# Query feature map in unsplit float32 on row and column tiles, and a straight-line attention loop

### Which function is being tuned?

```python
q = heads(query, Wq, bq, Sq)                                         # 32 batches, 100 queries, 16 heads of 32
k = heads(key, Wk, bk, Sk)                                           # 361 keys
v = heads(value, Wv, bv, Sk)
q_prime = jax.nn.relu(jnp.einsum('bhnd,fd->bhnf', q, Wqf))           # Wqf: 64 features x 32
k_prime = jax.nn.relu(jnp.einsum('bhnd,fd->bhnf', k, Wkf)) * attention_mask[:, None, :, None]
kv = jnp.einsum('bhnf,bhne->bhfe', k_prime, v)
qkv = jnp.einsum('bhmf,bhfe->bhme', q_prime, kv)
qk_sum = jnp.einsum('bhmf,bhf->bhm', q_prime, jnp.sum(k_prime, axis=2))[..., None]
out = qkv / (qk_sum + 1e-08)
```

### Which lines change?

The feature map of the queries is kept as one float32 matrix `fmap_q` of 128 rows (four copies of its 32 rows) by 64 columns, without a low part. ScalarE writes the projected queries once, as float32, all 128 rows in one instruction for each chunk of four heads; VectorE's pass over them is gone. TensorE then takes each head alone: 32 rows by 64 columns of the array, with 400 columns streaming; the even head of a pair goes to the lower half of a bank's partitions, the odd one to the upper half. Groups 2 to 5 are written out as straight code on all engines.

```diff
-            bdq = (sb("bdq_hi", [P, 2 * FD], F32R), sb("bdq_lo", [P, 2, 2 * FD], F32R))
+            fmap_q = sb("fmap_q", [P, FD])
...
-            qT = sb("qT", [P, NP, GQ], F32R)
+            qT = sb("qT", [P, KC, GQ])
...
-                with eng.Fori(SUM_GROUPS, GV_GROUPS) as g:
+                for g in range(SUM_GROUPS, GV_GROUPS):
                     group(g, "gv")
...
-                        act.wait_ge(zeros_ok, 4)
-                        for n, w in enumerate("qk", KC):
-                            act.wait_ge(setup_t, n + 1)
-                            for h in range(HPC):
-                                last = nc.scalar.activation(map_block(w, 0, h), setup_bank(n)[h * HD:(h + 1) * HD, 0:FD], ACT.Copy)
-                            last.then_inc(setup_hi, 1)
+                        act.wait_ge(setup_t, KC + 1)
+                        nc.scalar.activation(fmap_q[:, 0:FD // 2], setup_bank(KC)[:, 0:FD // 2], ACT.Copy).then_inc(setup_hi, 1)
+                        act.wait_ge(zeros_ok, 2)
+                        act.wait_ge(setup_t, KC + 2)
+                        for h in range(HPC):
+                            last = nc.scalar.activation(map_block(0, h), setup_bank(KC + 1)[h * HD:(h + 1) * HD, 0:FD], ACT.Copy)
+                        last.then_inc(setup_hi, 1)
...
-                                    for i in range(2):
-                                        rows = slice(i * 2 * HD, (i + 1) * 2 * HD)
-                                        nc.scalar.activation(qT[rows, 2 * c + i, :], m_bank(("qt", 0, c))[rows, 0:GQ],
-                                                             ACT.Identity, bias=bias_col[rows, 0, c:c + 1]).then_inc(qt_hi, 1)
+                                    nc.scalar.activation(qT[:, c, :], m_bank(("qt", 0, c))[:, 0:GQ], ACT.Identity,
+                                                         bias=bias_col[:, 0, c:c + 1]).then_inc(qt_ok, 1)
...
-                            if r == 0:
-                                for c in range(KC):
-                                    for i in range(2):
-                                        dve.wait_ge(qt_hi, (g * KC + c) * 2 + i + 1)
-                                        rows, others = (slice(j * 2 * HD, (j + 1) * 2 * HD) for j in (i, 1 - i))
-                                        last = nc.vector.scalar_tensor_tensor(
-                                            qT[others, 2 * c + i, :], m_bank(("qt", 0, c))[rows, 0:GQ], bias_col[rows, 0, c:c + 1],
-                                            qT[rows, 2 * c + i, :].bitcast(F32), ALU.add, ALU.subtract)
-                                    last.then_inc(qt_lo, 1)
...
-                                pe.wait_ge(qt_lo, (g + 1) * KC)
-                                for p in range(NP):
-                                    dst = m_take(g, ("qmap", 0, p))[:, 0:GQ]
-                                    nc.tensor.matmul(dst, bdq[0][:], qT[:, p, :], start=True, stop=False)
-                                    nc.tensor.matmul(dst, bdq[1][:, p % 2, :], qT[:, p, :], start=False, stop=True
-                                                     ).then_inc(qmap_mm, 1)
+                                for c in range(KC):
+                                    pe.wait_ge(qt_ok, g * KC + c + 1)
+                                    for k in range(HPC):
+                                        rows, cols = slice(k * HD, (k + 1) * HD), slice(k % 2 * FD, (k % 2 + 1) * FD)
+                                        if k % 2 == 0:
+                                            dst = m_take(g, ("qmap", 0, 2 * c + k // 2))
+                                        mapped = nc.tensor.matmul(dst[cols, 0:GQ], fmap_q[rows, :], qT[rows, c, :], start=True, stop=True)
+                                        if k % 2:
+                                            mapped.then_inc(qmap_mm, 1)
```

More of the change, by code:

```diff
@@ L111, in flamingo_gated_layer, with map_block @@
             bdk = (sb("bdk_hi", [P, F4], F32R), sb("bdk_lo", [P, F4], F32R))
-            bdq = (sb("bdq_hi", [P, 2 * FD], F32R), sb("bdq_lo", [P, 2, 2 * FD], F32R))
[L116 to L121, removed]
+            fmap_q = sb("fmap_q", [P, FD])
+            def map_block(part, h):
+                return bdk[part][h * HD:(h + 1) * HD, h * FD:(h + 1) * FD]
             bias_col = sb("bias_col", [P, 2, KC])
@@ L169, in flamingo_gated_layer @@
             wsum_mm, w_t = sem("wsum_mm"), sem("w_t")
-            ctx_hi, x_hi, kt_hi, qt_hi, qmap_ok, kvbd_top = (sem(n) for n in (
-                "ctx_hi", "x_hi", "kt_hi", "qt_hi", "qmap_ok", "kvbd_top"))
+            ctx_hi, x_hi, kt_hi, qt_ok, qmap_ok, kvbd_top = (sem(n) for n in (
+                "ctx_hi", "x_hi", "kt_hi", "qt_ok", "qmap_ok", "kvbd_top"))
             den_ok, asum_ok, ternb_ok, w_ok, tanh_ok = (sem(n) for n in ("den_ok", "asum_ok", "ternb_ok", "w_ok", "tanh_ok"))
-            ctx_lo, x_lo, kt_lo, qt_lo, v_ok, kmap_ok, kvbd_bot, attn_ok, ln_step, xhat_ok, recip_ok = (
-                sem(n) for n in ("ctx_lo", "x_lo", "kt_lo", "qt_lo", "v_ok", "kmap_ok", "kvbd_bot",
+            ctx_lo, x_lo, kt_lo, v_ok, kmap_ok, kvbd_bot, attn_ok, ln_step, xhat_ok, recip_ok = (
+                sem(n) for n in ("ctx_lo", "x_lo", "kt_lo", "v_ok", "kmap_ok", "kvbd_bot",
                                  "attn_ok", "ln_step", "xhat_ok", "recip_ok"))
@@ L206, in flamingo_gated_layer @@
                 "kt": lambda g, r, i: (kt_lo, (g * GB + r) * KC + i + 1),
-                "qt": lambda g, r, i: (qt_lo, g * KC + i + 1),
+                "qt": lambda g, r, i: (qt_ok, g * KC + i + 1),
                 "v": lambda g, r, i: (v_ok, (g * GB + r) * NT + i + 1),
@@ L565, in _ @@
                 def _(dve):
-                    for t in (*bdk, *bdq):
+                    for t in bdk:
                         nc.vector.memset(t[:].bitcast(F32), 0.0).then_inc(zeros_ok, 1)
@@ L583, in setup_small @@
                     def setup_small():
[L585 to L591, removed]
+                        dve.wait_ge(zeros_ok, 3)
+                        dve.wait_ge(setup_hi, KC + 1)
+                        nc.vector.tensor_copy(fmap_q[:, FD // 2:FD], setup_bank(KC)[:, FD // 2:FD]).then_inc(setup_lo, 1)
+                        dve.wait_ge(setup_hi, KC + 2)
+                        for h in range(HPC):
+                            last = nc.vector.tensor_tensor(map_block(1, h), setup_bank(KC + 1)[h * HD:(h + 1) * HD, 0:FD],
+                                                           map_block(0, h).bitcast(F32), ALU.subtract)
+                        last.then_inc(setup_lo, 1)
                         n = START_DONE - 1
```

### What did one profiled run look like?

How to read it: one execution, slowest core, us unless ns; L and a number is a source line. 1 busy time by engine, 2 the same in 40 slices (tenths; PEclk the granted TensorE clock), 3 DMA queues, 4 the chain that set the end, 5 groups by cost and what they waited for, 6 DMA issues and landing times. The chain is left out here.

```text
span 1430.6 us, 27688 instructions
## 1 busy us (share of the span) xinstructions
PE 1371.1 (96%) x10673; PEld 1115.8 (78%) x10711; DVE 956.8 (67%) x1787; ACT 557.5 (39%) x967; POOL 185.5 (13%) x230
## 2 busy tenths in 40 slices
PE   6999999999999999999999999999669999999997
PEld 5888999899889989988999998999645555555553
DVE  5457556655755665575567557666558888898984
ACT  3442433342233224223323422332126565655554
POOL 1000000000000000000000000000034444444441
PEclk9999999999999999999999999999879999999999
DMA  5242233312112131311213131211261111111110
GB/s 163 73 152 72 72 95 107 107 50 72 52 55 68 55 91 30 92 50 58 65 57 91 41 81 50 56 50 44 60 230 45 45 66 44 66 44 65 45 37 22
DMA packets 89845, 100.78 MB, mean 70 GB/s; under 512 B 30673, under 2 KB 55793, under 8 KB 89617
## 3 DMA queue, kind: packets, MB, share of 16 engines
q1 hardware_dynamic: 89456, 98.77, 22.9%
q10 hardware_dynamic: 288, 0.52, 0.2%
HBM read 79.87 MB, written 19.40 MB: 69 GB/s over the span
## 5 line engine op out<-in xcount | busy, mean ns | idle before, releaser
L1331 PE MATMUL fbank<-wgvT,hT 128*128 128x512 bf16 x775 | 182.4, 383 | 5.6 <-DVE u L1202 2.5
L686 DVE TENSOR_TENSOR vones<-bank,bv_bc 128x512 f32<-128x512 f32 (+1 forms) x96 | 66.3, 691 | 176.8 <-PE bank L757 176.8
L755 PE MATMUL bank<-ctxT_hi,wkT_hi 128*128 128x362 f32 x512 | 175.0, 342 | 9.0 <-issue 5.8
L756 PE MATMUL bank<-ctxT_lo,wkT_hi 128*128 128x362 f32 x512 | 170.6, 333 | 0.0
L757 PE MATMUL bank<-ctxT_hi,wkT_lo 128*128 128x362 f32 x512 | 170.1, 332 | 0.0
L755 PE MATMUL bank<-wvT_hi,ctxT_hi 128*128 128x512 f32 (+1 forms) x384 | 160.1, 417 | 4.1 <-DVE kT_lo L671 2.6
L1331 PEld LDWEIGHTS fbank<-wgvT,hT 128*128 128x128 bf16 x800 | 73.9, 99 | 99.9 <-issue 11.5
L756 PE MATMUL bank<-wvT_lo,ctxT_hi 128*128 128x512 f32 (+1 forms) x384 | 151.6, 395 | 0.0
L757 PE MATMUL bank<-wvT_hi,ctxT_lo 128*128 128x512 f32 (+1 forms) x384 | 151.3, 394 | 0.0
L517 ACT ACTIVATE kT_hi<-bank,bias_col 128x361 fp32r<-128x361 f32 x128 | 71.8, 563 | 188.9 <-PE bank L757 188.9
L671 DVE SCALAR_TENSOR_TENSOR kT_lo<-bank,bias_col,kT_hi 128x361 fp32r<-128x361 f32 x128 | 72.8, 591 | 101.0 <-ACT kT_hi L517 100.4
(11 more groups left out here) (154 smaller groups left out, 2655.5 us busy)
## 6 DMA issues: line engine op xcount, KB each, us to landing
ctx_nat<-in_ctx SPq DMA_DIRECT2D x32, 512.0 KB, 5.1
w_stage<-in_L_ffn_w_gv SPq DMA_DIRECT2D x32, 512.0 KB, 4.6
w_stage<-in_L_ffn_w_out SPq DMA_DIRECT2D x16, 512.0 KB, 4.5
ctx_nat<-in_ctx SPq DMA_DIRECT2D x32, 210.0 KB, 5.6
x_nat<-in_x SPq DMA_DIRECT2D x8, 800.0 KB
attn_scratch<-attn_sb SPq DMA_DIRECT2D x32, 200.0 KB, 3.0
w_stage<-attn_scratch SPq DMA_DIRECT2D x25, 256.0 KB, 2.9
w_stage<-in_x SPq DMA_DIRECT2D x25, 256.0 KB, 3.0
```

Source lines behind the costliest of these rows:

```text
L686: nc.vector.tensor_tensor(vones[0:n, j, HD:HD + NH * HD], m_bank(("v", r, j))[0:n, :], bv_bc[0:n, :], ALU.add).then_inc(v_ok, 1)
L755: nc.tensor.matmul(out_, lh, rh, start=(k == 0), stop=False)
L756: nc.tensor.matmul(out_, lh, rl, start=False, stop=False)
L1331: last = nc.tensor.matmul(bank[GV[j % 2][w]][:], hT[:, c, :], wgvT[:, c, w * HID + j * 512:w * HID + (j + 1) * 512], start=(c == 0), stop= ...
```

### What were the times without the change?

| | us |
|---|---|
| median of 3 runs | 1433.02 (1429.95 to 1433.95) |
| profiled execution, its own time | 1432.31 |
| span in the profile | 1430.6 |
| TensorE matmul busy | 1371.1 (96%) |
| VectorE busy | 956.8 (67%) |
| ScalarE busy | 557.5 (39%) |

### Did it help?

Run time went down by 0.67%.

| | before | after |
|---|---|---|
| median, us | 1432.01 (1429.55 to 1435.25, 6 runs) | 1423.32 (1419.77 to 1424.42, 6 runs) |
| ratio | | 0.9933, 95% interval 0.9913 to 0.9952 |
| span of the profiled execution, us | 1430.6 | 1421.0 |

The account below looks back on a forecast made before the run. The prediction took TensorE to bound the attention stage. Its terms, 1433 + 19 (map) - 6 (loop returns) - 1 (start wait), gave 1445 us; the stated forecast was 1444 us, range 1424 to 1456.

Parts of the forecast that it names:

- the price of the new map: Query map on TensorE: 5.5 us a group against 3.17 us before, adding 2.3 us in each of eight groups, +19 us.
- the rate of the kv product: Nearest row for the query map: 63 ns for a head's two records, 0.98 ns a column; upper bound 6.3 us a group.
- The other side named in the prediction: Query map: four heads overlap, about 2.8 us, evictions at 3.28 us set the pace; run near 1426 us; faster 0.25.
- a longer map lengthens the run one for one: Attention stage: TensorE has few gaps, so time added to its stream lengthens the run by as much; +19 us.
- the three issue waits: TensorE's waits at three returns of the loop, 5.8 us together, which straight code drops; counted as -6 us.
- the freed engines would give nothing: Dropped VectorE pass (32 pairs of about 1.28 us) and shorter ScalarE pass run beside TensorE; nothing counted for them.
- The wait at the start for the low part of the query map: At the kernel's start, a wait of 2.2 us, to fall by perhaps half; counted as -1 us.

### Why was the prediction wrong, and what of it held?

The main cause of the measured outcome is the loop. The change gained 8.7 us, and straight code alone gains as much, as far as the noise lets one say: with nothing but the loop over groups 2 to 5 written out, the kernel took 1424.35 us against 1431.56 us before, a ratio of 0.9934, where the whole change has 0.9933. With the loop put back on TensorE alone the changed kernel took 1434.51 us, and with the loop put back on all engines, so with the new map alone, 1436.79 us.

The step that failed is the price of the new map. The prediction took the rate of the kv product, in which two column halves work side by side, for the rate of the map, which gave 6.3 us a group; it then took part of that as a fixed cost and came to 5.5 us, 2.3 us more than before and +19 us in eight groups. For two heads at a time that number was right, with some luck in the step from 6.3 to 5.5, which no row supports: with each head spread over all 128 rows, so that only the column halves keep heads apart, the stage took 5.53 us. But the changed kernel gives each head 32 rows of its own as well, and then four heads run at once: the weight loads come in fours, 0.33 us apart, and a group's map takes 3.50 us, 0.3 us more than the 3.17 us of before. By the length of the stages, 41.11 us where it was 40.84 us, eight groups cost some 2 us in place of 19 us. (In the whole runs of straight code even that doesn't show: 1424.35 us with the old map, 1423.32 us with the new one.) kv could not show this, since both of its halves use the same rows. The Trainium skill, "TensorEngine Tiling (Array Packing)", section "Key Properties", says that tiles on different parts of the array load weights and multiply in parallel; the trace agrees, with four at a time on 32 by 64 tiles and two on 128 by 64 tiles.

The other side named in the prediction, that all four heads of a chunk overlap and the run ends near 1426 us, is what happened; it had put 0.25 on a faster kernel. There the evictions were said to set the pace as before and nothing to be added; they do set it (the fifth pair of heads waits until ScalarE has emptied a bank, and its eight evictions take 3.28 us), and 0.3 us a group is added. That a longer map lengthens the run one for one held: with each head spread over all rows it took 2.03 us longer, and so (2.02 us) did the first batch of a group. (The prediction's terms add up to 1445 us, and its forecast says 1444 us; nothing hangs on that.)

The loop was undersized. The prediction counted the three issue waits, 5.8 us. The stretches that end with a return became 6.5 us shorter in all, and the clock was not counted at all: in the profiled execution, behind two of the three returns TensorE's granted clock fell to its lower level, 1.2 GHz, and the first batch of the next group took 42.3 and 42.4 us where it takes 40.84 us at full clock, 3.0 us together. A third fall, at the start of group 2, follows a wait for the set-up of the output weights (1.9 us before, 1.5 us in straight code); it also came in two of three kernels with straight code, so it doesn't need the loop. So by the stages of that trace the loop cost about 9.5 us, where the whole runs gave 7.2 us (5.7 to 13.2) for it; and 9.5 - 2 = 7.5 us is near the measured 8.7 us. The rest lies outside the loop and the map: the third fall of the clock, another in the last batch of the attention part (44.0 us before, 42.6 us after), and a feed-forward part 2.0 us longer, which no run isolates. The clock differs between executions of one kernel, and the time goes with it: the kernel before took 1426.5 us at a mean granted clock of 0.986 in the shortest of 23 executions and 1436.2 us at 0.981 in the longest.

Under the new map the loop costs more: put back into the changed kernel (1423.32 us) it costs 13.5 us, and on TensorE alone 11.2 us, against 7.2 us under the old map. Why is open.

That the freed engines would give nothing was right. VectorE lost 40 us of work and ScalarE 21 us, and the stretches of batches 1 to 3 without a return stayed at 82.14 and 82.12 us. The time that VectorE won became waiting. The rows show it for the mask-and-relu pass over the mapped keys, L713 before and L701 after, and for the dropped pass over the queries, L704 (busy us, mean ns, idle us ahead of it); first before:

```profile
L713 DVE TENSOR_SCALAR kmap<-bank,mask_cur 128x512 f32<-128x512 f32 (+1 forms) x192 | 129.4, 743 | 1.0
L704 DVE SCALAR_TENSOR_TENSOR qT<-bank,bias_col,qT 64x400 fp32r<-64x400 f32 x64 | 40.5, 633 | 33.4 <-ACT qT L542 32.9
```

and after:

```profile
L701 DVE TENSOR_SCALAR kmap<-bank,mask_cur 128x512 f32<-128x512 f32 (+1 forms) x192 | 130.8, 744 | 66.1 <-PE bank L745 65.3
```

Some 33 of these 66.1 us of waiting aren't new: before, they stood ahead of the dropped pass (33.4 us). The other 33 us take the place of most of its 40.5 us of work.

The wait at the start for the low part of the query map fell from 2.2 us to 1.1 us, as forecast.

Open: what a return spends its 2 us on. The label "issue" says only that nothing the profile shows was waited for. The Trainium skill, "Runtime: NRT & Kernel Launch", section "Instruction fetch mechanics", says that a taken branch out of the current window of instructions makes the sequencer fetch its target before it goes on. The traces agree as far as they go: the instruction queue q8 moved 82, 83 and 82 packets in the three kernels with a loop on TensorE, one of them with no other engine in a loop, and 75 or 76 in the three without, so about two more for each return. But in the wait of the kernel before from 523.17 to 525.38 us no packet of any queue started; the last one of q8 had started at 522.66 us, the next started at 525.95 us. No run tells the fetch from the rest of the return.

### What carries over to other kernels?

Where one engine is busy without a gap, a hardware loop on it is paid at every return, 2.0 to 2.5 us each in the kernel before, and there half as much again in the clock behind it: count both, and the price is the engine's own, whatever the others do. When matmuls use a part of the array, read the overlap from matmuls that lie on its rows and columns in the same way; a price taken from column halves alone, two heads in 0.67 us, was twice too high here, since four heads took no longer. And work taken from engines that wait anyway moved nothing.

### What did the runs show of the hardware?

Unsplit float32 costs TensorE two records of 0.33 us for 400 columns of one head, so 0.67 us, yet four heads on 32 by 64 tiles finish in about the same time, and 16 heads take 3.50 us with the evictions in the way; two matmuls of a split map on the full array did a pair of heads in 0.37 us.

The clock did not follow the length of the wait: behind the return at 525 us, with the longest wait of the three (2.2 us), the granted clock stayed at 1.00, and behind the two others, with waits of 1.8 us, it fell to half. In the changed kernel with the loop on TensorE alone a wait of 1.85 us left it at 1.00, and waits of 2.55 and 3.17 us brought it down; with the loop on all engines it fell behind waits of 2.47 and 2.29 us and stayed at 1.00 behind one of 2.30 us. Windows of 7 us around the three returns of the kernel before (length, busy us, granted clock behind the last busy time; 0.76 is a mean of 1.00 and 0.50):

```profile
396.00:403.00 7.00, 5.20 (x27) 5.02 (x26) 4.59 (x8) 2.00 (x6) 0.19 (x1) 0.76 0.11 30
523.00:530.00 7.00, 4.79 (x32) 4.58 (x31) 5.34 (x8) 1.68 (x5) 0.00 (x0) 1.00 0.14 33
648.00:655.00 7.00, 5.25 (x26) 5.01 (x26) 4.74 (x8) 2.15 (x6) 0.19 (x1) 0.76 0.12 31
```
